# Graph layer: head with rows stored part by part, weight rows on ScalarE's queue, first routing ahead of sources, third table's zeros last

## The edit

SyncE stores the four parts of `g_rows` as they are made, with the source rows' round trip ahead of them and the second group's loads among them. The loads of W's edge rows move from SyncE's queue to ScalarE's. VectorE makes the first routing's `rest` and `picked` before X and S of the first group, and so before its waits for the sources and the early stores. The third table's zeros are started by ScalarE after `pieces_2` of the head instead of at quad 9. The first turn's 30 scatters take the tables in a new order, which begins with the first two tables alone.

```diff
+        first_turn = [0, 1] * 3 + [2, 0, 2, 1] * 3 + [2, 0, 1] * 4
+
+        def table_of(n, c):
+            order = first_turn if isinstance(n, int) and n == 0 else [i % TABLES for i in range(STEPS * CH)]
+            return order[c], order[:c].count(order[c])
...
@@ SyncE
             load_redges(0, 0)
             load_edges(0, 0)
+            sp.wait_ge(by_chunk_set, 1)
+            sp.dma_start(src_dram.rearrange("(g c) -> g c", c=2 * GROUP), src_by_chunk.rearrange("g r c -> g (r c)")).then_inc(by_chunk_out, 16)
+
+            def store_rows(i):
+                sp.wait_ge(g_set, min(-(-cuts[i + 1] // QUAD), QUADS))
+                sp.dma_start(all_at(g_dram, cuts[i], cuts[i + 1]), g_sb[:, cuts[i]:cuts[i + 1], :]).then_inc(g_early_out if i < 2 else g_out, 16)
+
+            store_rows(0)
             sp.wait_ge(zeros_set, 1)
             sp.dma_start(g_dram[NP:NP + P, :], zeros[:, 0:F]).then_inc(g_out, 16)
-            load_edge_weights()
-            load_edges(1, 1)
-            load_redges(1, 1)
-            sp.wait_ge(by_chunk_set, 1)
-            sp.dma_start(src_dram.rearrange("(g c) -> g c", c=2 * GROUP), src_by_chunk.rearrange("g r c -> g (r c)")).then_inc(by_chunk_out, 16)
             sp.wait_ge(by_chunk_out, 16)
             load_sources(0, 0)
+            store_rows(1)
+            load_edges(1, 1)
             load_sources(1, 1)
-            for i in range(4):
-                sp.wait_ge(g_set, min(-(-cuts[i + 1] // QUAD), QUADS))
-                sp.dma_start(all_at(g_dram, cuts[i], cuts[i + 1]), g_sb[:, cuts[i]:cuts[i + 1], :]).then_inc(g_early_out if i < 2 else g_out, 16)
+            store_rows(2)
+            store_rows(3)
+            load_redges(1, 1)
             sp.wait_ge(bases_set, 1)
...
@@ ScalarE
                 if q == 2:
                     start_table(1)
-                if q == 9:
-                    start_table(2)
+                if q == 3:
+                    load_edge_weights()
...
                     pieces_2(0, 0)
+                    if main:
+                        start_table(2)
                     scale(0, 0, 0)
@@ GpSimd
-                        r = c % TABLES
-                        if first and c < TABLES:
+                        r, done = table_of(n, c)
+                        if first and done == 0:
                             if in_main[0]:
                                 pool.wait_ge(table_set[r], 16)
                         else:
-                            pool.wait_ge(table_done[r], (n * per_turn + c // TABLES) * 16)
+                            pool.wait_ge(table_done[r], (n * per_turn + done) * 16)
@@ VectorE
+                    pieces_rest(0, 0)
+                    for h in range(len(COUNTS)):
+                        pick(0, h)
                     make_X(0, 0, 0, 0)
                     if main:
                         dve.wait_ge(g_early_out, 32)
                     make_S(0, 0, 0)
-                    pieces_rest(0, 0)
-                    for h in range(len(COUNTS)):
-                        pick(0, h)
                     pieces_3(0, 0)
```

More of the change, by code:

```diff
@@ L372, in _ @@
                     sp.dma_start(x_sb[p0:p1, t0:t1, :], rows_at(x, p0, p1, t0, t1)).then_inc(x_in[i], 16)
[L374 to L381, removed]
             def load_edges(s, group):
@@ L519, in copy_hT, with load_edge_weights @@
                 act.copy(hT_sb[:, q % 2, 0:n, :], hT_ps[q % 2][:, 0:n * P].rearrange("p (t c) -> p t c", c=P)).then_inc(hT_set, 1)
+            def load_edge_weights():
+                act.wait_ge(g_slots_set, 1)
+                for s in range(STEPS):
+                    act.dma_start(G_s[WIN_S:ONE, s, 0:F], W[F:F + D, :]).then_inc(we_in, 16)
+                for s in range(2):
+                    act.dma_start(G_r[WIN_R:P, s, :], W[F:F + D, :]).then_inc(we_in, 16)
+                act.dma_start(we_sb[WIN_R:P, :], W[F:F + D, :]).then_inc(we_in, 16)
+                act.dma_start(we_sb[WIN_S:WIN_R, :], W[F:F + D, :]).then_inc(we_in, 16)
             for q in range(QUADS):
```

## What the kernel has to compute

```python
h = jnp.maximum(_layernorm(x, axis=-1), 0.0)          # x: 6250 x 128, f32
msg_x = norm[:, None] * h[col]                        # 206250 edges, sorted by col
agg = segment_sum(msg_x, row, num_segments=6250)
agg_e = segment_sum(norm[:, None] * edge_attr, row, num_segments=6250)   # edge_attr: 32 wide
return x + concatenate([agg, agg_e], axis=1) @ W + b  # row = src, col = dst
```

## Where the time went without the edit

| what | us |
|---|---|
| median of 3 runs | 2044.47 (2044.42 to 2049.96) |
| profiled execution: its time, its span | 2048.54, 2046.7 |
| GpSimd scatters, 972: busy | 1628.6 |
| GpSimd idle just before scatters: issue | 291.0 |
| VectorE, TensorE (matmul), ScalarE busy | 1762.8, 1730.3, 1102.4 |
| chain that ended last: GpSimd | 71% of the span |

### Its profile

The page is one execution under the profiler, slowest core; times in us unless marked ns, Lnnn a source line. Parts: engine busy times, 40 slices in busy tenths (PEclk is TensorE's granted clock), DMA queues, the critical chain, the costliest instruction groups (busy, mean ns, idle before and its releaser), DMA issues.

```text
span 2046.7 us, 43376 instructions
## 1 busy us (share of the span) xinstructions
PE 1730.3 (85%) x14441; PEld 1539.2 (75%) x14441; DVE 1762.8 (86%) x4540; ACT 1102.4 (54%) x2588; POOL 1639.8 (80%) x997
## 2 busy tenths in 40 slices
PE   4688888898888889888888988888898888889861
PEld 4577777787777778777777877777787777778861
DVE  6688888888889888888988988898898888888855
ACT  5555555555555555555555555555555555555520
POOL 2488888888888888888888888888888888888881
PEclk9899999999999999999999999999999999999975
DMA  9755555555555555555555555555555555555437
GB/s 308 183 85 93 85 85 90 87 77 92 87 85 84 93 83 78 94 85 84 90 88 84 79 93 83 85 94 86 83 87 85 84 89 90 84 76 86 57 35 259
DMA packets 301478, 197.22 MB, mean 96 GB/s; under 512 B 109233, under 2 KB 268497, under 8 KB 300740
## 3 DMA queue, kind: packets, MB, share of 16 engines
q0 software_dynamic: 139968, 63.76, 33.4%
q1 hardware_dynamic: 156520, 116.30, 21.3%
q10 hardware_dynamic: 4762, 14.29, 1.9%
HBM read 113.91 MB, written 80.31 MB: 95 GB/s over the span
## 4 chain that ended last, share of the span: by engine, by line
POOL 71%; issue 19%; DMA 4%; PE 3%; DVE 2%; SPq 1%; ACT 1%; POOLq 0%; DVEq 0%; ACTq 0%
POOL table L694 70%; DMA table<-area_g,index 3%; PE Mr_ps L1124 1%; SPq L474 1%; DMA area_g<-table 1%; PE Or_ps L1134 1%; DMA g_rows<-area_g 0%; DVE area_x L881 0%; DVE area_g L776 0%; PE Ys_ps L1076 0%; DVE stats L786 0%; PE Mr_ps L1036 0%; ACT area_h L511 0%; PE R_ps L1045 0%; DVE ends L761 0%
## 5 line engine op out<-in xcount | busy, mean ns | idle before, releaser
L694 POOL DMA_INDIRECT table<-area_g,index x972 | 1628.6, 1676 | 350.6 <-issue 291.0
L1124 PE MATMUL Mr_ps<-area_x 125*128 125x128 f32 x3136 | 472.6, 290 | 215.4 <-DVE area_x L881 210.5
L1124 PEld LDWEIGHTS Mr_ps<-area_x 125*128 125x128 f32 x3136 | 391.2, 193 | 314.2 <-DVE area_x L881 304.0
L889 DVE TENSOR_TENSOR xb_sb<-xb_sb,Or_ps 128x384 f32<-128x384 f32 (+1 forms) x480 | 281.6, 587 | 219.0 <-PE Or_ps L1134 215.3
L1134 PE MATMUL Or_ps<-G_r,area_x 128*128 128x128 f32 x3136 | 447.0, 281 | 15.8 <-DVE xb_sb L889 15.7
L881 DVE SCALAR_TENSOR_TENSOR area_x<-ramp,area_x 125x128 f32<-125x128 f32 x1568 | 451.4, 345 | 0.0
L1101 PE MATMUL R_ps<-OH,pay 128*101 128x512 bf16 (+1 forms) x1920 | 439.2, 337 | 3.2 <-DVE OH L867 2.4
L583 ACT COPY area_x<-Mr_ps 128x384 f32<-128x384 f32 (+1 forms) x480 | 243.5, 507 | 367.0 <-PE Mr_ps L1124 353.4
L1134 PEld LDWEIGHTS Or_ps<-G_r,area_x 128*128 128x128 f32 x3136 | 394.2, 194 | 18.2 <-issue 18.2
L867 DVE TENSOR_SCALAR OH<-wide,pos,valid 128x1226 bf16<-128x1226 f16 x640 | 389.8, 610 | 0.1
L554 ACT COPY area_g<-Ys_ps 128x387 f32<-128x387 f32 x324 | 155.8, 481 | 292.0 <-PE Ys_ps L1076 266.1
(11 more groups left out here) (121 smaller groups left out, 993.4 us busy)
## 6 DMA issues: line engine op xcount, KB each, us to landing
src_bc<-src_by_chunk_rows SPq DMA_DIRECT2D x162, 384.0 KB
ea_s<-in_edge_attr_dram SPq DMA_DIRECT2D x162, 96.0 KB
table<-area_g,index POOLq DMA_INDIRECT x972, 3.5
ea_r<-in_edge_attr_dram SPq DMA_DIRECT2D x32, 320.0 KB
table<-zeros ACTq DMA_DIRECT2D x2, 3136.0 KB, 19.6
G_s<-g_rows SPq DMA_DIRECT2D x162, 32.0 KB, 3.2
table<-b_rows ACTq DMA_DIRECT2D x1, 3136.0 KB, 16.5
area_h<-table SPq DMA_DIRECT2D x7, 448.0 KB, 8.6
```

Source lines behind the costliest of these rows:

```text
L694: pool.indirect_dma_start(tables[r], to, of, None, compute_op=ALU.add, engine_sem=over).then_inc(table_done[r], 16)
L889: dve.tensor_tensor(xb_sb[:, h0:h0 + k, :], xb_sb[:, h0:h0 + k, :], Or_ps[:, 0:k * P].rearrange("p (k c) -> p k c", c=P), ALU.add).then_in ...
L1124: last = pe.matmul(Mr_ps[:, i * P:(i + 1) * P], XT[0:SLOTS, (par + s) % 2, h0 + i - HIS[s], 0:P], LW[0:SLOTS, (par + 1 + j) % 2, i, :], st ...
```

## Timing with the edit

The edit hardly moved the run time (+0.38%).

The changed kernel took 2055.41 us, median of five runs (2053.23 to 2056.99), beside 2047.97 us (2044.42 to 2049.96) for the kernel before. The ratio is 1.0038, with a 95% interval of 1.0027 to 1.0049: a small loss, clear of the noise. The profiled execution took 2055.41 us at a span of 2053.6. GpSimd's scatters are as busy as before.

A forecast was written before the change was run, and what follows sets the result against it. GpSimd's nearly back-to-back scatter-adds were taken to set the end. From 2044.5 us for the kernel before, less 8 for the head, plus 12.5 for the first turn's table order, came 2049 us, range 2041 to 2055.

The forecast's parts named there:

- GpSimd sets the end: Whole kernel: GpSimd issues 972 scatter-adds nearly back to back, so any shift of the first scatter goes whole into the end.
- The head gains 8 us: Head, before the first scatter: stores and sources sent earlier start it near 65.5 instead of 73.70, 6 to 10 us gained.
- The waits that were to vanish: Head, VectorE before S: waits of 5.35 us for source rows and 3.08 for early g_rows stores, 8.4 together, would go.
- the window load: Head, after the last g_rows store: that store lands near 55 and the window comes near 59, against 64.04 before.
- The new table order costs 9 to 16 us: First turn: eight same-table repeats on every second scatter each wait 1.1 to 2.0 us more, 12.5 us taken.
- A gap in the first turn goes whole into the end: First turn's scatters: time lost between them, taken as 12.5 us, lengthens the whole kernel by the same amount.
- The sum: Whole kernel: 2044.5 - 8 + 12.5 = 2049 us, range 2041 to 2055, a small loss, probably within 0.3%.

## Looking back

### Why the prediction was wrong

**The main cause: the weight rows on ScalarE's queue.** The change moved nine loads of 16 KB from SyncE's queue to ScalarE's, behind two table fills of 3136 KB each. The first five issues took 15.85 us, 10.79 of them the first alone, and ScalarE, which also computes the head, stood 20.27 us (called the hold here). Before, it had waited there 7.09 us for VectorE, so the third part of the head began 13.2 us later. With these loads put back on SyncE's queue, and the rest of the change kept, the kernel took 2044.44 us instead of 2055.41; its ratio to the kernel before went from 1.0038 to 0.9986, about 10.6 us. The first scatter moved by 10.8 us. Left on ScalarE but issued ahead of the fills, the nine took 4.1 us and the kernel 2045.66 us. The prediction did not name this part of the change at all: it put ScalarE's issuing at nothing. It counted what the change took out of the way of the stores, and not what it put on an engine that the head's chain runs through.

**GpSimd sets the end, so an earlier or later first scatter goes whole into it.** Right for the head: 10.8 us at the first scatter became 10.6 us at the end when the weight rows alone were moved back.

**The head gains 8 us, with the first scatter near 65.5.** This is the step that failed. The first scatter came at 81.03, 7.33 us later than before, because of the hold. And even without the hold, with the weight rows on SyncE, the gain was 3.5 us (70.23). The waits that were to vanish did vanish: VectorE's 5.35 and 3.08 us for the sources and the early stores are gone. The mis-sized term is the window load. The last store was estimated to land near 55 and the window near 59. With the weight rows on SyncE the last store did land at 55.12, though the last part of g was finished 1.65 us later than before (50.31 against 48.66). But the window was issued only at 56.79, and TensorE got it at 63.09: 8.0 us after the store had landed, where the prediction had used some 4 us. The third table's 3.1 MB, taken out of the stores' way, were in flight just then (issued at 51.19, landed 13.1 us later). With that fill put back at its old place the last two stores took 11.0 and 12.3 us instead of 4.8 and 6.7, the window was used 2.1 us after its issue instead of 6.3, and the first scatter came at 72.63: moving the fill is a gain, of 2.4 us, but the prediction took the bytes as gone.

**The new table order costs 9 to 16 us in the first turn, 12.5 taken.** The mechanism was right: of the eight scatters that repeat a table on every second scatter, seven waited for a landing. The size was off. Without the usual issue gap of 0.30 us each, the eight waits come to 7.5 us, 0.9 on average and 0 to 2.55 each, not 1.1 to 2.0. With the plain order restored the first turn was 6.2 us shorter.

**A gap in the first turn goes whole into the end.** That failed. With the plain order, and the weight rows still on ScalarE, the thirty-first scatter, the first of the second turn, started 8.1 us earlier (140.61 against 148.68), and the kernel took 2053.77 us, 1.6 less. With the weight rows on SyncE in both, the orders differed by 5.6 us at the thirty-first scatter, and the kernels took 2044.44 us with the new order and 2044.55 with the plain one, about 1.2 us apart by the ratios and not to be told apart.

In the eight profiled executions the stretch from the thirty-first to the last scatter took 1860.9 to 1864.0 us in the four kernels with the new order and 1864.8 to 1868.2 in the four with the plain one. Most turns of 30 scatters take 59.4 us in all of them. The kernels with the plain order each have two or three single turns of 61.0 to 61.5 us; of those with the new order three have none and one has one. So nothing ran faster after the first turn: single stalls were fewer. Waits of scatters for landings after the first turn sum to 2.6 to 4.3 us with the new order and 5.6 to 8.7 with the plain one; without the issue gap in each wait that explains about 2 of the 5 us between the means, and the scatters' own busy time, 1573.5 to 1577.7 us against 1576.6 to 1579.4, about 3. ScalarE's copies also differ: with the new order they wait for scatters to land all the way (347 to 358 us in all, against 14 to 141 with the plain order). What makes the stalls rarer was not isolated, and stays open.

**The sum.** 2049 us (2041 to 2055) was forecast, and 2055.41 measured. Against the kernel before, the loss of some 7.5 us is 10.6 us for the hold, less about 3 for the rest of the change (ratio 0.9986 without the hold). The loss that was forecast, from the table order, is at the end not to be told from nothing. So that a loss came, and only 0.4 us above the stated range, is luck: the hold was left out, and an order was counted whose cost did not reach the end. The base of the sum was off too, by 3.5 us: 2044.5 was the median of three runs of the kernel before, and the median of five was 2047.97. Taken over its own base the forecast was a loss of 4.5 us, and at most 10.5.

### What to carry to other kernels

When a transfer moves to the queue of an engine that computes, look at what that queue holds already: the engine pays for the issue in its own time, and behind megabytes of fills the nine issues here took five times as long as ahead of them (20.8 against 4.1 us). Here the small loads cost the engine least when they were issued before the large ones. A delay ahead of the stream that sets the pace shifted the end nearly one for one (10.8 us became 10.6); delays of 5.6 and 8.1 us inside its first turn hardly reached the end, for a reason that stays open. So compare starts at several points, and not only the first and the last. And an idle time that a trace puts down to "issue" can be the engine's own queue: look at the transfers that it issues in that stretch.

### What the runs showed of the hardware

- Issuing a 16 KB load on ScalarE took about 0.45 us ahead of the fills (nine in 4.1 us, from 6.75). Behind two fills of 3136 KB in the same queue the first took 10.79 us and each of the other eight 1.1 to 1.6 us. In the kernel before with only these loads moved, the nine took 11.6 us (22.49 to 34.12). The Trainium skill, page "DMA: Bandwidth & Descriptors", section "Issuing engines are not separate DMA queues", says that issuing from several engines only saves the time on the sequencer that the issue takes, and calls that usually small relative to the DMA itself. The traces agree so far as they show no gain in bandwidth (411 GB/s after and 404 before, from 30 to 40 us), but the time was not small here: it was 20.8 us of ScalarE.
- While TensorE had no matmul from 30 to 40 us, its granted clock was 0.52 there and 0.50 from 40 to 50, the lower of its two levels (1.2 of 2.4 GHz), and 0.96 from 50 to 60; before, it was 0.67, 1.00 and 0.51, the last again in a stretch without a matmul. So the hold also let TensorE resume at the lower level.
- VectorE's cast of 128x2 values, started at 24.4 to 24.7 us, took 0.17 us in the three kernels where GpSimd's cast of the sources had ended by then (23.2 to 24.2 us), and 0.87 to 1.49 us in the five where that cast still ran (to between 25.9 and 27.3 us). In the changed kernel with the weight rows on SyncE the two delays (0.87 instead of 0.17, and 2.19 instead of 0.96 in the next large operation) set the third part of the head back by 1.9 us.
